# Attention entry: head 0's query rows split on VectorE, keys first on ScalarE, residual copies moved, late rows stacked last

### What is the reference?

```python
h = h + attention(layernorm(h))          # h: 784 tokens of 64 features per image
# attention, 8 heads of rank 32:
q = einsum("btd,hrd->bhtr", x, Q)
k = einsum("bud,hrd->bhur", x, K)
attn = softmax(einsum("bhtr,bhur->bhtu", q, k) / sqrt(64))
out = einsum("bhte,hef->btf", einsum("bhtu,bue->bhte", attn, x), VO)
```

### What does the change do?

VectorE copies and subtracts head 0's 32 query rows from PSUM straight into QZ; the two copies of ScalarE into QZ go. ScalarE makes the high parts of the two key halves first and that of the queries last, once VectorE has finished QZ; VectorE's differences follow in the same order. The projections go to PSUM banks 4, 5 and 2. The residual copies (OUT, routerc) move from VectorE to ScalarE, behind the stack of head 0. The DMAs that stack heads 1 to 3's queries wait for three high parts and three differences, where they waited for one of each. GpSimd stacks the low parts of head 0 ahead of the rows of the second half (late_stack(1)). In tiles 0 and 1 the six products run with both key halves inside each pair, and the pair with the low keys comes last.

```diff
--- before.py
+++ after.py
@@ -259,7 +259,7 @@
         LAST_BANKS = (CTX_BANK, SCORE_BANKS[0])
         ROUTER_AT = NT * D
         XV_BANK, HT_BANK = 6, 7
-        QK_BANKS = (0, 1, 2)
+        QK_BANKS = (4, 5, 2)
 
 
         STEPS = range(FIRST_STEP, HEADS * KT + 1)
@@ -299,8 +299,8 @@
         def query_stack(engine, n):
 
             g, s = n // HG, n % HG
-            engine.wait_ge(qk_hi, 3 * g + 1)
-            engine.wait_ge(qk_lo[g], 1)
+            engine.wait_ge(qk_hi, (3, 4)[g])
+            engine.wait_ge(qk_lo[g], (3, 1)[g])
             for k, src in enumerate((QH, QH, QL)):
                 engine.dma_start(Qs[k * R:(k + 1) * R, n, :].bitcast(F32), src[s * R:(s + 1) * R, g, :].bitcast(F32))\
                   .then_inc(queries_in[n], 16)
@@ -414,11 +414,11 @@
                 pool.wait_ge(late_rows, 2 * h + 2)
 
             late_stack(0)
-            late_stack(1)
             for n, (dst, source, row) in enumerate(((Ks, KL, R), (Qs, QL, 2 * R))):
                 pool.wait_ge(qk_lo[0], 3)
                 nc.gpsimd.tensor_copy(dst[row:row + R, 0, :], source[0:R, 0, :].bitcast(F32)).then_inc(stacked_lo, 1)
                 pool.wait_ge(stacked_lo, n + 1)
+            late_stack(1)
 
             for n in POOL_KEYS[:1]:
                 key_stack(pool, n)
@@ -548,17 +548,10 @@
                 scalar.wait_ge(qk_full, n + 1)
                 nc.scalar.activation(parts(n, 0)[0], bank(QK_BANKS[n]), ACT.Copy).then_inc(qk_hi, 1)
 
-            def set_apart(k):
-
-                scalar.wait_ge(cleared, 4)
-                scalar.wait_ge((qk_hi, qk_lo[0])[k], 1)
-                nc.scalar.activation(QZ[0:R, k, :], (QH, QL)[k][0:R, 0, :].bitcast(F32), ACT.Copy).then_inc(apart, 1)
-
-            high_part(0)
-            set_apart(0)
             high_part(1)
             high_part(2)
-            set_apart(1)
+            scalar.wait_ge(apart, 2)
+            high_part(0)
 
             def stack_head(k):
 
@@ -569,6 +562,9 @@
 
             stack_head(0)
             stack_head(1)
+            scalar.wait_ge(h_turned, 1)
+            nc.scalar.activation(OUT[:, :, :], P[0:T, HT_BANK, 0:NT * D].rearrange("p (t d) -> p t d", d=D), ACT.Copy)
+            nc.scalar.activation(routerc[:, :], P[0:D, HT_BANK, ROUTER_AT:ROUTER_AT + E1], ACT.Copy).then_inc(out_started, 1)
 
             def projected(n):
                 scalar.wait_ge(ring_full, RING_AT["project", n] + 1)
@@ -913,21 +909,19 @@
                 slot_free("tile", k)
                 if k == DIRECT or n > 0 and t == 0:
                     stack_in(n)
-                for c in range(2):
-                    dst = P[0:T, slot("tile", k)[c], 0:HALF]
-                    if k < 2:
-
-                        pe.wait_ge(qk_lo[0], min(2 * k + c + 1, 3))
-                    if k < DIRECT:
-
-                        pairs = ((0, KH), (0, KL), (1, KH))
-                        for i, (q, key) in enumerate(pairs):
+                banks = [P[0:T, b, 0:HALF] for b in slot("tile", k)]
+                if k < DIRECT:
+
+                    for i, (q, key) in enumerate(((0, KH), (1, KH), (0, KL))):
+                        for c in range(2):
                             if k == 0:
                                 pe.wait_ge(apart, q + 1)
-                                pe.wait_ge(qk_hi if key is KH else qk_lo[0], c + 2)
-                            last = mm(dst, QZ[:, q, t * T:(t + 1) * T], key[:, 0, c * HALF:(c + 1) * HALF], i == 0, i == len(pairs) - 1)
-                    else:
-                        last = mm(dst, Qs[0:3 * R, n, t * T:(t + 1) * T], Ks[0:3 * R, n, c * HALF:(c + 1) * HALF])
+                                pe.wait_ge(qk_lo[0] if key is KL else qk_hi, c + 1)
+                            last = mm(banks[c], QZ[:, q, t * T:(t + 1) * T], key[:, 0, c * HALF:(c + 1) * HALF], i == 0, i == 2,
+                                      skip_group_check=True)
+                else:
+                    for c in range(2):
+                        last = mm(banks[c], Qs[0:3 * R, n, t * T:(t + 1) * T], Ks[0:3 * R, n, c * HALF:(c + 1) * HALF])
                 last.then_inc(max_full, 1)
 
             def max_turn(n):
@@ -1315,20 +1309,18 @@
                 nc.vector.scalar_tensor_tensor(H[:, part_of(n)], P[:, SUM_BANK, part_of(n)], col("sb3"), H[:, part_of(n)], ALU.add, ALU.add)\
                   .then_inc(h_ready, 1)
 
-            def residual():
-                vector.wait_ge(h_turned, 1)
-                nc.vector.tensor_copy(routerc[:, :], P[0:D, HT_BANK, ROUTER_AT:ROUTER_AT + E1])
-                nc.vector.tensor_copy(OUT[:, :, :], P[0:T, HT_BANK, 0:NT * D].rearrange("p (t d) -> p t d", d=D)).then_inc(out_started, 1)
-
             norm(ATT)
 
-            for n in range(3):
+            vector.wait_ge(cleared, 4)
+            vector.wait_ge(qk_full, 1)
+            nc.vector.tensor_copy(QZ[0:R, 0, :], P[0:R, QK_BANKS[0], 0:HALF]).then_inc(apart, 1)
+            vector.wait_ge(apart, 1)
+            nc.vector.tensor_tensor(QZ[0:R, 1, :], P[0:R, QK_BANKS[0], 0:HALF], QZ[0:R, 0, :].bitcast(F32), ALU.subtract).then_inc(apart, 1)
+            for at, n in enumerate((1, 2, 0)):
 
                 hi, lo = parts(n, 0)
-                vector.wait_ge(qk_hi, n + 1)
+                vector.wait_ge(qk_hi, at + 1)
                 nc.vector.tensor_tensor(lo, bank(QK_BANKS[n]), hi.bitcast(F32), ALU.subtract).then_inc(qk_lo[0], 1)
-                if n == 0:
-                    residual()
 
             def row_max(k):
                 vector.wait_ge(max_full, SLOT_AT["tile", k] + 1)
```

### What does the profiler show before the change?

The page is one execution under the profiler, slowest core; times in us unless marked ns, Lnnn a source line. Parts: engine busy times, 40 slices in busy tenths (PEclk is TensorE's granted clock), DMA queues, the critical chain, the costliest instruction groups (busy, mean ns, idle before and its releaser), DMA issues.

```text
span 122.1 us, 1935 instructions; the slowest of 8 cores (120.2 to 122.1 us)
## 1 busy us (share of the span) xinstructions
PE 112.2 (92%) x653; PEld 66.2 (54%) x653; DVE 75.2 (62%) x203; ACT 66.7 (55%) x151; POOL 34.3 (28%) x54
## 2 busy tenths in 40 slices
PE   6999999989999999978899999999999999989940
PEld 2347744546644457657554456565457498755520
DVE  0354676664874343789999888968875341277640
ACT  4002867896897335957672348575566274138500
POOL 7960004660642003985760000000000417011000
PEclk9999999999999999999999999999999999999999
DMA  3999920000000000166586440000000000000002
GB/s 79 269 268 314 283 77 0 3 0 3 0 0 0 5 0 0 48 156 152 129 194 150 107 108 0 0 0 0 0 0 8 0 0 5 0 0 0 0 14 85
DMA packets 3657, 7.50 MB, mean 61 GB/s; under 512 B 876, under 2 KB 2060, under 8 KB 3648
## 3 DMA queue, kind: packets, MB, share of 16 engines
q1 hardware_dynamic: 3216, 6.33, 19.2%
q0 software_dynamic: 288, 0.90, 3.2%
q10 hardware_dynamic: 144, 0.15, 0.5%
HBM read 3.92 MB, written 0.30 MB: 35 GB/s over the span
## 4 chain that ended last, share of the span: by engine, by line
PE 69%; ACT 13%; DVE 10%; issue 2%; POOL 1%; DVEq 0%; ACTq 0%; POOLq 0%
PE P L641 67%; DVE nmx L1336 2%; ACT rs L458 2%; ACT rs L460 2%; ACT Ks L568 1%; DVE OUT L1398 1%; ACT L509 1%; PE P L936 1%; DVE xhat L1204 1%; POOL xs L389 1%; ACT Qs L568 1%; ACT QZ L555 1%; ACT sq L468 1%; ACT act L498 1%; DVE tokens L1158 1%
## 5 line engine op out<-in xcount | busy, mean ns | idle before, releaser
L1336 DVE TENSOR_REDUCE nmx<-P 98x1 f32<-98x784 f32 x32 | 30.2, 971 | 5.4 <-PE P L641 4.9
L581 ACT ACTIVATE PT<-P 112x392 f32<-112x392 f32 x42 | 18.5, 499 | 11.2 <-PE P L641 10.8
L641 PE MATMUL P<-PT,XV 112*64 112x392 f32 (+1 forms) x112 | 21.1, 419 | 0.0
L641 PE MATMUL P<-zeros 128*128 128x512 bf16 x59 | 19.3, 435 | 1.0 <-DVE zeros L1116 1.0
L641 PE MATMUL P<-Qs,Ks 104*112 104x392 f32 x56 | 17.5, 380 | 0.2 <-ACT PT L581 0.2
L641 PE MATMUL P<-Ks,Qs 96*98 96x392 f32 x60 | 15.4, 353 | 1.2 <-ACT Ks L568 0.7
L443 POOL TENSOR_TENSOR OUT<-OUT,part 98x256 f32<-98x256 f32 x6 | 4.4, 729 | 35.8 <-DVE part L1371 35.4
L641 PEld LDWEIGHTS P<-Qs,Ks 104*112 104x112 f32 x56 | 9.2, 175 | 8.8 <-issue 4.3
L641 PEld LDWEIGHTS P<-PT,XV 112*64 112x64 f32 x112 | 8.8, 136 | 5.3 <-issue 3.1
L641 PEld LDWEIGHTS P<-Ks,Qs 96*98 96x98 f32 x60 | 9.2, 164 | 2.8 <-DVE nmx L1336 2.0
L641 PEld LDWEIGHTS P<-zeros 128*128 128x128 bf16 x59 | 6.0, 113 | 8.6 <-issue 4.7
(11 more groups left out here) (238 smaller groups left out, 190.5 us busy)
## 6 DMA issues: line engine op xcount, KB each, us to landing
Ks<-KH SPq DMA_DIRECT2D x8, 98.0 KB, 2.2
Qs<-QH SPq DMA_DIRECT2D x14, 49.0 KB, 2.0
weights_moe<-table_moe SPq DMA_DIRECT2D x1, 640.5 KB, 10.1
XT<-xt SPq DMA_DIRECT2D x2, 294.0 KB
XF<-xf SPq DMA_DIRECT2D x2, 294.0 KB, 7.0
Ks<-KH POOLq DMA_DIRECT2D x6, 98.0 KB, 2.7
weights_att<-table_att SPq DMA_DIRECT2D x1, 544.5 KB, 11.9
weights_mid<-table_mid SPq DMA_DIRECT2D x1, 516.5 KB, 7.8
```

The source lines that it names most:

```text
L581: nc.scalar.activation(PT[n % SLOTS][:, u, :], P[0:TK, ring_bank("score", s), 0:HALF], ACT.Exp, scale=float(D) ** -0.5)\
L641: return nc.tensor.matmul(dst, lhsT, rhs, start=start, stop=stop, **more)
L1336: nc.vector.tensor_reduce(nmx[:, k // NT % 2, k % NT:k % NT + 1], P[0:T, b0:b0 + 2, 0:HALF], AX.XY, ALU.max, negate=True)\
```

### How long did it take before?

| | before |
|---|---|
| median of 3 runs | 124.27 us (124.07 to 124.31) |
| profiled execution | 123.92 us, span 122.1 us on the slowest core, 120.2 to 122.1 over the cores |
| busy share of the span | TensorE 92%, VectorE 62%, ScalarE 55%, GpSimd 28% |
| chain that ended last | TensorE 69%, ScalarE 13%, VectorE 10% |
| granted TensorE clock | 1.0 in each of the 40 slices |
| TensorE waits for ScalarE's stack copy of the keys (tile 2) | 0.71 us |
| TensorE's two products of tile 4 | from 55.05 us, 0.71 us |
| first turn of the maxima on TensorE | 56.06 us |

### Did it help?

The kernel now needs 1.0% more time.

The kernel after takes 125.60 us, median of 9 runs (124.96 to 126.23), against 124.31 us for the kernel before in the same session: a ratio of 1.0103, 95% interval 1.0079 to 1.0127. It is slower, by about 1.3 us, where 0.6 had been forecast, and the time lies above the forecast range of 124.1 to 125.4 us.

A forecast was written before the change was run, and what follows sets the result against it. The prediction took a relay between engines, not one busy engine, as the bound. Head 1's keys add 0.7 us, head 0's 0.6 us gain becomes idle, and most of the 0.7 reaches the end: 124.9 us, range 124.1 to 125.4.

The forecast's parts named there:

- The branch through head 1's keys: Head 1's query DMAs issue 1.5 us later, its last key DMA lands at 56.0, row of maxima ends 0.7 later.
- The branch through head 0's stack: ScalarE's stack copies end near 52.45, not 53.04; VectorE finishes tile 3 about 0.6 us earlier, which becomes idle time.
- The strongest way to the other side: Head 1's keys land before TensorE reaches tile 4, near 54.4; 0.6 us reaches the end, giving 123.7 us; chance faster 0.18.
- how much reaches the end: Behind the row of maxima TensorE holds the waits nearly without a gap, so most of the 0.7 us reaches the end.
- What the prediction passed over: Residual copies on ScalarE and later rows on GpSimd were to fit into waits; no size given.

### Why was the prediction right in direction and too small?

**The main cause.** The change lets ScalarE and VectorE finish the queries' high and low parts last, and the DMAs that stack head 1's queries can only start behind them. They start 1.53 us later, head 1's key DMAs stand behind them in the same queue, and the last of these lands 2.17 us after its issue. TensorE waits 1.15 us for it with tile 4, the first of head 1; VectorE can't write head 0's row of maxima before it has reduced tile 4; the first score comes 0.8 us later. That is 0.8 of the 1.28 us that the change costs. With only this later wait and GpSimd's later rows put into the kernel before, the kernel took 124.96 us against 124.05, a ratio of 1.0093 (1.0060 to 1.0126), where the whole change gave 1.0103 and, in a second session, 1.0094. With the queries made first again and all else of the change kept, the ratio was 1.0017 (0.9990 to 1.0044).

**The branch through head 1's keys (right, and slightly too small).** The prediction had the query DMAs 1.5 us later, the last key DMA of head 1 landing at 56.0 us and the row of maxima done 0.7 us later. Counted from the projection, the DMAs moved by 1.53; the landing, at 55.54 us in a span whose projection starts 0.42 us earlier, is at 55.96 on the scale of the kernel before; the row moved by 0.78.

**The branch through head 0's stack (right in kind).** The prediction had ScalarE's stack copies, and with them VectorE's reduction of tile 3, the last of head 0, done about 0.6 us earlier, to no use. The maxima were ready 0.42 us earlier, and VectorE then sat idle for 1.12 us. The gain on ScalarE's side is real, but it ended ahead of a wait that had become longer.

**The strongest way to the other side (did not come).** The prediction's rival had head 1's keys landed before TensorE comes to tile 4, near 54.4 us, so that the 0.6 us would be won. They came 1.5 us later than that on the same scale, and on all eight cores of the profile TensorE waited for them.

**The step that failed: how much reaches the end.** The prediction took 0.7 us for the entry, the way from the projection to the first score, and let "most of" it reach the end, which gave 0.6 us and 124.9 us. That term was too small in both factors. The prediction's own figures add up to 0.64 us before rounding, and they leave out the 0.14 us between the landing and TensorE's product; the first score was late by 0.79 to 0.84 us on every core. And nothing of it was soaked up: from the first score to the tail's first transpose both kernels take 49.5 to 49.6 us. That makes 125.1 us, inside the range. The measured loss is 1.28 us (0.0103 of 124.31), with an interval that begins at 0.98. So at least 0.14 us of the first session's loss, and nearly 0.5 by its middle, came on top, and the prediction had no term for it. In a second session the loss is 1.17 us, with an interval from 0.77 to 1.58, which contains the entry's loss.

The cause of this rest stays open. What the profiles show is that three stages outside the entry vary between executions of one and the same kernel. The first query projection begins anywhere from 45.3 to 47.0 us on the cores of the profiles, and the slowest core sets the time. The tail takes 1.3 us more on the cores whose clock falls there. And the last stage, from the end of the last operation on the result to the end of the span, in which the output is stored, took 3.1 to 4.6 us over the cores in two executions of the kernel before, but 3.8 to 4.7 us in one and 3.1 to 3.9 us in another of the kernel after. On the slowest cores of the profiles before and after, whose spans differ by 2.1 us, the start gives -0.42 us, the entry 0.79, the tail 1.29 and the storing 0.46. How often the clock falls doesn't settle it: a mean clock under 0.985 stood on 22 of 72 core executions of the kernel after and, on another chip, on 26 of 176 of the kernel before, but on 8 of 32 and 21 of 104 where both ran on one chip. On that chip the cores with a higher mean clock also took 1.1 us longer with the change, on the average. Five more products in TensorE's new wait gave a ratio of 1.0083 (1.0050 to 1.0115), which decides nothing.

**What the prediction passed over: GpSimd's later rows.** It said that they and the residual copies fit into waits. The later rows did more: they kept the loss small. With the later wait alone in the kernel before, GpSimd's key DMAs of head 2 went out 0.64 us ahead of the last key DMA of head 1, which then took 3.46 us to land instead of the 2.14 us that it took with the later rows added, and the kernel took 127.84 us against 124.83, ratio 1.0225. The longer landing is not all of that: on four of the eight cores TensorE's clock fell to half behind this wait, and their first score came 13.6 to 14.3 us after the projection, against 12.9 to 13.1 us on the others.

The Trainium skill, in "DMA: Bandwidth & Descriptors", section "Rules for kernel authors", says to issue a DMA early, compute, and wait on its semaphore late, so that the fixed setup cost overlaps. The trace agrees: the same landing of about 2.2 us costs nothing when the issue stands 2.96 us ahead of the tile, as with the queries made first again, and holds TensorE for 1.15 us when it stands 2.30 us ahead, as in the kernel after.

The variant in which ScalarE makes the queries' high part at the same time as VectorE splits head 0's rows from the same PSUM bank has not been measured, as nothing in it orders the two reads. The Trainium skill, in "PSUM — Partial Sum Buffer", section "PSUM bank collisions raise a hardware error", says that two engines must not access one bank within the same 32 partitions at the same time, reads included; no run here shows it.

### What carries over to other kernels?

When the order of several products is changed, look up everything that each of them releases. Here no copy on an engine needed the queries' parts early any more, but these parts were the trigger of a queue of six DMA issues, 0.52 to 0.58 us each, with a tile at its far end. A faster branch is worth nothing where the other branch of the same join becomes the longer one; work out both to the join and compare. And in a queue that is issued in order, the wait of the first DMA is a wait of all those behind it, also of those whose own data had long been ready: the keys' differences stood at 49.73 us in the kernel after, and their DMAs began at 52.19.

### What did the runs show of the hardware?

The landing of a 98 KB DMA went with what another engine had issued just before: it took 2.14 to 2.19 us on all eight cores of the kernel with the later wait and the later rows, where GpSimd's first DMA came 0.3 us after it, and 3.44 to 3.61 us on all eight of the kernel with the later wait alone, where that one came 0.6 to 0.7 us ahead. GpSimd's order of work was the only difference between these two kernels, which ran on different chips; how its DMAs delay the other one, no run shows.

TensorE's clock fell in the tail of some cores, before and after the change alike. These are windows of one us on core 5 of the kernel after (window, length, TensorE busy and its instructions, granted clock, DMA share, GB/s):

```profile
108.00:109.00 1.00, 0.45 (x3) 1.00 0.00 0
109.00:110.00 1.00, 1.00 (x11) 1.00 0.00 0
110.00:111.00 1.00, 1.00 (x11) 0.93 0.00 0
111.00:112.00 1.00, 1.00 (x5) 0.50 0.00 0
112.00:113.00 1.00, 1.00 (x4) 0.50 0.00 0
113.00:114.00 1.00, 1.00 (x4) 0.50 0.00 0
114.00:115.00 1.00, 1.00 (x7) 0.86 0.00 0
```

For about three us the engine runs at 1.2 instead of 2.4 GHz, after a stretch in which it was busy for 0.45 of one us. That stretch alone doesn't decide it: core 0 of the same execution was busy for 0.51 of the same us and kept its full clock. From the first transpose to the start of the last operation on the result the tail takes 11.8 us on the cores with this fall and 10.5 us on the others, before and after alike; core 4 of the kernel before had it too, and hid it by an early start (its first query projection began at 45.83 us).

With the later wait alone put into the kernel before, the clock fell in the entry too. These are windows of two us on core 0 and then on core 3 of that kernel:

```profile
56.00:58.00 2.00, 0.46 (x2) 0.94 0.61 163
58.00:60.00 2.00, 2.00 (x10) 0.50 0.41 99
```

```profile
56.00:58.00 2.00, 0.58 (x4) 1.00 0.59 176
58.00:60.00 2.00, 1.80 (x15) 1.00 0.41 100
```

Both cores waited for the same DMA and had TensorE idle for most of a window; one fell to half the clock and one did not. Four of the eight cores fell there, and their first score came 13.6 to 14.3 us after the projection, against 12.9 to 13.1 us on the others.
